# Multiplying mask and count on VectorE in both halves of a row, with four spill buffers

**Trace summary.** One profiled execution on the slowest core, in us unless ns is written; L12 is line 12 of the kernel. 1 busy time (PEld: TensorE's weight loads), 2 busy tenths in 40 slices (PEclk: granted clock), 3 DMA queues, 4 the chain that ended last, 5 costly groups with the idle time before them and its releaser, 6 DMA issues.

```text
span 711.6 us, 18759 instructions
## 1 busy us (share of the span) xinstructions
PE 681.2 (96%) x7632; PEld 357.0 (50%) x7632; DVE 465.8 (65%) x498; ACT 382.4 (54%) x676; POOL 23.8 (3%) x59
## 2 busy tenths in 40 slices
PE   7999999999999978689999999999999999999995
PEld 2455555555555544555565565544444444455553
DVE  3679999999999985442454645456146336468884
ACT  1165565565666544667777767624113323377773
POOL 1001010100001000000000000000000000000000
PEclk7799999999999998999999999999999999999998
DMA  9899999999999998479999999999999999645501
GB/s 275 351 415 389 423 408 428 402 420 409 392 425 406 428 381 342 193 238 334 329 365 342 353 337 344 372 383 382 386 397 429 419 399 403 225 162 174 197 2 74
DMA packets 35376, 240.77 MB, mean 338 GB/s; under 512 B 3904, under 2 KB 4224, under 8 KB 14464
## 3 DMA queue, kind: packets, MB, share of 16 engines
q1 hardware_dynamic: 29568, 226.95, 82.4%
q10 hardware_dynamic: 5760, 13.11, 4.7%
HBM read 225.63 MB, written 14.42 MB: 337 GB/s over the span
## 4 chain that ended last, share of the span: by engine, by line
PE 86%; DMA 7%; DVE 3%; ACT 3%; issue 1%; SPq 0%; ACTq 0%; DVEq 0%
PE psum L633 24%; PE psum L497 21%; PE psum L608 17%; PE psum L529 7%; PE psum L676 6%; DMA row_spill<-stage 5%; PE psum L680 5%; PE psum L526 3%; PE psum L481 1%; DMA w_bytes<-x_cols 1%; PE psum L577 1%; PE psum L473 1%; PE psum L586 1%; DVE halves L1033 1%; ACT stage L757 1%
## 5 line engine op out<-in xcount | busy, mean ns | idle before, releaser
L633 PE MATMUL psum<-adj,t 128*64 128x256 f32 (+1 forms) x1216 | 206.2, 447 | 1.4 <-ACT hT L806 1.4
L757 ACT ACTIVATE w_bytes<-psum,odd 128x512 f32 (+1 forms) x200 | 129.8, 686 | 91.5 <-PE psum L529 89.9
L497 PE MATMUL psum<-adj,e_now 128*64 128x512 f32 x640 | 169.7, 602 | 0.0
L929 DVE TENSOR_TENSOR_SCAN halves<-halves 128x1280 bf16<-128x1280 bf16 x48 | 137.0, 2854 | 1.7
L633 PEld LDWEIGHTS psum<-adj,t 128*64 128x64 f32 x1216 | 80.4, 137 | 63.5 <-issue 56.8
L608 PE MATMUL psum<-halves,hi_mid 128*64 128x512 bf16 x800 | 100.2, 380 | 1.6 <-DVE halves L1033 1.5
L1041 DVE TENSOR_SCALAR halves<-adj 128x2560 bf16<-128x2560 f32 x32 | 47.6, 1494 | 81.0 <-DMA adj<-adj_cols 44.1
L676 PE MATMUL psum<-halves,rest_w 128*64 128x256 bf16 x624 | 84.0, 285 | 2.6 <-issue 1.6
L680 PE MATMUL psum<-halves,rank_w 128*64 128x256 bf16 x640 | 85.4, 272 | 0.0
L526 PEld LDWEIGHTS psum<-minus_ident,halves 128*64 128x64 bf16 x960 | 54.4, 110 | 27.1 <-issue 20.5
L529 PEld LDWEIGHTS psum<-big_ident,halves 128*64 128x64 bf16 x960 | 54.1, 110 | 24.6 <-issue 24.6
(11 more groups left out here) (88 smaller groups left out, 639.2 us busy)
## 6 DMA issues: line engine op xcount, KB each, us to landing
adj<-adj_cols SPq DMA_DIRECT2D x80, 1280.0 KB, 8.6
adj<-adj_rows SPq DMA_DIRECT2D x64, 1280.0 KB, 8.8
t<-adj_rows SPq DMA_DIRECT2D x16, 1280.0 KB, 8.9
adj<-w_spill SPq DMA_DIRECT2D x8, 1280.0 KB, 5.9
w_spill<-hi_mid ACTq DMA_DIRECT2D x16, 320.0 KB, 8.5
w_spill<-stage ACTq DMA_DIRECT2D x16, 320.0 KB, 8.5
row_spill<-stage ACTq DMA_DIRECT2D x8, 320.0 KB, 6.8
adj<-row_spill SPq DMA_DIRECT2D x2, 1280.0 KB, 7.2
```

Of the source, the lines that this page charges most:

```text
L497: last = nc.tensor.matmul(bank(c // 2)[low_row:low_row + D, :], e_now[:, r, :], a_slot(j % A_RING)[:, k * CHUNK:(k + 1) * CHUNK], start=fi ...
L633: last = nc.tensor.matmul(bank(H_BANK)[upper * D:(upper + 1) * D, c0:c1], t[:, UNIT * g + b, :], adj[:, g % RING, b * CHUNK + c0:b * CHUNK ...
L757: nc.scalar.activation(to, bank(turn_bank(i, n, last_tile)), ACT.Relu, bias=odd[:, int(SINGLE[half]):int(SINGLE[half]) + 1])\
L929: scanned = nc.vector.tensor_tensor_scan(scan, odds, evens, start, ALU.add, ALU.add)
```

**Starting point.**

| | before |
|---|---|
| median of three runs | 714.6 us |
| profiled execution | 713.57 us, span 711.6 us |
| TensorE busy | 681.2 us, 96% |
| VectorE busy | 465.8 us, 65% |
| ScalarE busy | 382.4 us, 54% |
| share of the chain: transfers `row_spill<-stage` | 5% |
| 165 to 195 us: TensorE, VectorE busy | 29.87, 28.27 of 30 us |
| 165 to 195 us: granted clock, transfers | 1.00, 406 GB/s, engines' share 1.00 |
| 255 to 270 us: TensorE busy, granted clock | 8.55 of 15 us, 0.88 |

**Computes.**

```python
def layer0(x, adj):                      # e: x times small weights, per node
    h = adj @ (adj.T @ e)
    return layernorm(h) * gamma + beta + x
def layer1(x, adj):
    support = x @ weight
    mask = (adj != 0).astype(support.dtype)
    rank = jnp.cumsum(mask, axis=1)
    deg = rank[:, -1:]
    k = jnp.minimum(deg, 100.0)
    pos = rank - (deg - k)
    w = mask * jnp.where(pos > 0, 0.5 ** (k - pos), 0.0)
    return w @ support + bias
x = layernorm(x + layer0(x, adj))
x = layernorm(x + layer1(x, adj))
```

**Modification.** VectorE multiplies mask and count in both halves, and both multiplications come after the second scan of the row. Every block is turned by one pair of products. The spilled rows go through four staging buffers, two of them in `low`, each with a semaphore of its own. `INSERT` stays as it was.

```diff
-SINGLE = (False, True)
+SINGLE = (True, True)
...
+        low_bytes = low[:, :, :].rearrange("p b d -> p (b d)").bitcast(U8)
+        row_stages = [stage[:, 0, :], stage[:, 1, :], low_bytes[:, 0:WIDE], low_bytes[:, WIDE:2 * WIDE]]
...
-                    to = stage[:, half, n * CHUNK:(n + 1) * CHUNK]
-                    if n == 0 and m >= 2 * SPILL_ROW + 2:
-                        act.wait_ge(row_spilled, 16 * (m - 2 * SPILL_ROW - 1))
+                    to = row_stages[m % 4][:, n * CHUNK:(n + 1) * CHUNK]
+                    if n == 0 and m >= 2 * SPILL_ROW + 4:
+                        act.wait_ge(row_spilled[m % 4], 16 * ((m - 2 * SPILL_ROW) // 4))
...
-            def count_rows(body, i, half):
+            def mask_row(body, i, half):
...
                     dve.wait_ge(rows_turned, TURNS * (m - 1))
-                    if not half and not SINGLE[1]:
-                        dve.wait_ge(row_counts, m)
...
+            def scan_row(body, i, half):
+                m = 2 * SCANNED * body + (2 * i + half)
                 dve.wait_ge(row_masks, m + 1)
                 if half:
-                    dve.wait_ge(row_counts, m)
+                    dve.wait_ge(row_scans, m)
...
-                scanned = nc.vector.tensor_tensor_scan(scan, odds, evens, start, ALU.add, ALU.add)
-                if not SINGLE[half]:
-                    scanned.then_inc(row_counts, 1)
-                    return
-                scanned.then_inc(row_scans, 1)
-                dve.wait_ge(row_scans, SCANNED * body + i + 1)
+                nc.vector.tensor_tensor_scan(scan, odds, evens, start, ALU.add, ALU.add).then_inc(row_scans, 1)
+
+            def count_masks(body, i, half):
+                m = 2 * SCANNED * body + (2 * i + half)
...
+                dve.wait_ge(row_scans, m - half + 2)
                 nc.vector.tensor_tensor(two[:, :, cols], two[:, :, cols],
                                         scan.unsqueeze(1).to_broadcast([P, 2, PAIRED]), ALU.mult)\
                     .then_inc(row_counts, 1)
+
+            def count_row(body, i):
+                for half in range(2):
+                    mask_row(body, i, half)
+                    scan_row(body, i, half)
+                for half in range(2):
+                    count_masks(body, i, half)
```

More of the change, by code:

```diff
@@ L247, in adjacency_layers @@
         row_counts = sem("row_counts")
-        row_spilled = sem("row_spilled")
+        row_spilled = [sem(f"row_spilled{i}") for i in range(4)]
         rows_turned = sem("rows_turned")
@@ L375, in _ @@
                 sp.wait_ge(spill, 16 * FULL * UNITS // len(stages))
-            sp.wait_ge(row_spilled, 16 * 2 * (ROWS - SPILL_ROW))
+            for spill in row_spilled:
+                sp.wait_ge(spill, 16 * 2 * (ROWS - SPILL_ROW) // 4)
             for n in range(2 * (CHUNKS - RESIDENT)):
@@ L742, in spill_row @@
                 act.wait_ge(row_bytes, TURNS * (m + 1))
-                nc.scalar.dma_start(row_flat[m // 2 - SPILL_ROW, m % 2, :, :], stage[:, m % 2, :].bitcast(F32))\
-                    .then_inc(row_spilled, 16)
+                nc.scalar.dma_start(row_flat[m // 2 - SPILL_ROW, m % 2, :, :], row_stages[m % 4].bitcast(F32))\
+                    .then_inc(row_spilled[m % 4], 16)
             def write_row_byte(body, i, n, row=None, last_tile=False):
@@ L834, in chunk_b @@
                         if first and place < 2 and g < len(stages):
-                            act.wait_ge(row_spilled, 16 * 2 * (ROWS - SPILL_ROW))
+                            act.wait_ge(row_spilled[place], 16 * 2 * (ROWS - SPILL_ROW) // 4)
                         if not (first and g < len(stages)):
@@ L919, in count_rows @@
                     .then_inc(row_masks, 1)
+            def scan_row(body, i, half):
+                m = 2 * SCANNED * body + (2 * i + half)
                 dve.wait_ge(row_masks, m + 1)
                 if half:
-                    dve.wait_ge(row_counts, m)
+                    dve.wait_ge(row_scans, m)
                 scan = halves[:, SCAN_0 + PAIRED * half:SCAN_0 + PAIRED * half + PAIRED]
                 odds = halves[:, ODD_0 - 1 + PAIRED * half:ODD_0 - 1 + PAIRED * half + PAIRED]
-                evens = halves[:, cols]
+                evens = halves[:, PAIRED * half:PAIRED * half + PAIRED]
                 start = halves[:, SCAN_0 + PAIRED - 1:SCAN_0 + PAIRED] if half else COUNT_0
-                scanned = nc.vector.tensor_tensor_scan(scan, odds, evens, start, ALU.add, ALU.add)
-                if not SINGLE[half]:
-                    scanned.then_inc(row_counts, 1)
-                    return
-                scanned.then_inc(row_scans, 1)
-                dve.wait_ge(row_scans, SCANNED * body + i + 1)
+                nc.vector.tensor_tensor_scan(scan, odds, evens, start, ALU.add, ALU.add).then_inc(row_scans, 1)
+            def count_masks(body, i, half):
+                m = 2 * SCANNED * body + (2 * i + half)
+                cols = slice(PAIRED * half, PAIRED * half + PAIRED)
+                scan = halves[:, SCAN_0 + PAIRED * half:SCAN_0 + PAIRED * half + PAIRED]
+                dve.wait_ge(row_scans, m - half + 2)
                 nc.vector.tensor_tensor(two[:, :, cols], two[:, :, cols],
@@ L944, in _ @@
             dve.wait_ge(consts_made, CONSTS_FIRST)
-            count_rows(0, 0, 0)
+            mask_row(0, 0, 0)
+            scan_row(0, 0, 0)
             dve.wait_ge(inputs_in, 16 * 3)
@@ L967, in _ @@
                     .then_inc(e_step, 1)
-            count_rows(0, 0, 1)
+            mask_row(0, 0, 1)
+            scan_row(0, 0, 1)
+            for half in range(2):
+                count_masks(0, 0, half)
             for i in range(1, SCANNED):
-                for half in range(2):
-                    count_rows(0, i, half)
+                count_row(0, i)
             with dve.Fori(1, BODIES) as body:
                 for i in range(SCANNED):
-                    for half in range(2):
-                        count_rows(body, i, half)
+                    count_row(body, i)
             a, b_ = (n[:, :, :] for n in norm)
```

**Effect.** Slower: a run takes 13.3% more time than it did.

The changed kernel takes 810.0 us (median of four runs, 809.58 to 810.25) against 714.2 us for the kernel before; the ratio is 1.133, 95% interval 1.129 to 1.138. The forecast was 760 us with a range of 738 to 784: the direction held, the size did not.

What follows compares the result with a forecast made beforehand. It took waits between VectorE and TensorE in the first pass as the bound, 40.5 us per turn of the loop. Sum: 714.6 + 60 (order) - 20 (buffers) + 5 (clock) = 760 us, range 738 to 784.

Steps and rivals of the forecast that it cites:

- the order on VectorE: First pass: first half's multiplication comes after both scans; the next row's first mask waits for TensorE's turning; 8.6 us more per turn.
- The ring: First pass, per row: VectorE's 10.2 us, then exposed turning; 40.5 us per turn of the loop, 60 us counted over 24 rows.
- the forecast's terms: First-pass loop, per row: 10.2 us of VectorE work plus turning of 2.0, 2.8 and 4.5 us for the three rows.
- its 0.7 us for handovers: First-pass loop: about 0.7 us per turn for handovers between engines, included in the 40.5 us.
- the clock's term: First pass: TensorE waits some 4 us a row; granted clock averaged 0.88 in the stretch where it idled; 5 us added.
- VectorE's extra work: First pass: one more multiplication of 1.49 us a row, 4.5 us a turn, where only 1.8 of 31.9 us are free.
- The forecast's bare cost of VectorE: Strongest way to not slower: 34.9 us a turn, 24 more in all, total about 702 us; faster 0.04, within 0.5% 0.03.
- The saved products: First half of a row on TensorE: 20 pairs instead of 40, saving about 1.1 us a row, 3.4 us a turn.
- The four buffers: Row spills, last turn: most waits go; together 5% of the chain, 36 us, of which 20 us counted as gain.

**Why the direction was right and the size wrong.**

**The main cause is the order on VectorE.** The first half's multiplication comes after the second half's scan, and the next row's first mask waits until TensorE has turned that first half. So VectorE's 10.2 us (mask, scan, mask, scan, multiplication) and TensorE's turning stand one after the other from row to row of the 24. With the same work on both engines, but the first half's product written to a place of its own right behind its scan, the kernel took 724.0 us instead of 810.0: 86.0 of the 109.5 us that lie between the changed kernel and the kernel before with four staging buffers (700.5 us). Order and place were changed together there. The kernel before with nothing changed but TensorE told of the first half only after the second scan took 792.6 us, 78.1 more than the 714.4 beside it.

**The ring was forecast rightly and counted a little short.** A ring is here a circle of waits: VectorE's next row waits for TensorE's turning, and that for VectorE's product. The forecast gave 40.5 us per turn of the loop at full clock, 8.6 more than before, and took 60 us for the pass. With TensorE kept busy through its waits, and so at full clock, a turn is 41.0 us and the kernel takes 771.5 us: 71.0 more than the 700.5 us of the kernel before with four buffers. The three rows of such a turn take 12.6, 13.3 and 15.1 us, where the forecast's terms, without its 0.7 us for handovers, give 12.2, 13.0 and 14.7. The forecast then lost time twice: 8.6 us times 8 turns is 69, and not about 65, and it took off 5 more because the first and last rows were to lie in part outside the ring. Nearly all eight turns pay in full (9.1 us times 8 is 73).

**The step that failed is the clock's term: 5 us forecast, 38.5 measured.** The forecast saw that TensorE would wait some 4 us a row (the trace has 4.06, 4.11 and 4.08) and knew a stretch with a granted clock of 0.88 on average, but took that mean (TensorE was busy 8.55 of the 15 us), and did not work out what the lower level does inside the ring. Behind such a wait the clock is at the lower of its two levels, 1.2 instead of 2.4 GHz (granted clock 0.50 from 184 to 186 us, right behind the wait of 4.06 us): in four of every six rows the next four products with `e` take 1.71 us, not 0.86, and a group of turning 0.43, not 0.22. In the other two rows, whose waits were 3.55 and 4.12 us, the slow stretch begins during the first four products, which take 1.0 and 1.2 us. The trace of the kernel before had the price already, in its chain, behind a wait of 6.07 us in the last turn:

```profile
269.94 1.71 PE psum L497 x4
```

The slow products stand just where VectorE waits, so the time they lose lengthens the ring: 46.1 instead of 41.0 us per turn, 5.1 times 8 = 41 us. With 3.4 us of idle products ahead of each such wait 0.4 to 0.5 us of it was left, the granted clock was 1.00, and 810.0 - 771.5 = 38.5 us came back. Off the ring the lower clock cost little: in the kernel with the product in a place of its own TensorE waited up to 2.8 us too, and its granted clock was 0.95 from 70 to 214 us, but VectorE's masks waited for it 0.9 us in the whole first pass. The Trainium skill's "TensorE: Matmul & The Clock Gate", section "HAM oscillation — how this bites in real kernels", describes a loop in which the wait in each tile lets the clock fall, so that every tile starts slow; the trace here agrees, with 1.71 us behind the wait and 0.86 us a little later in the row.

**VectorE's extra work costs what its rows say.** One more multiplication of 1.49 us a row makes VectorE's own work 34.9 us a turn of the loop, where 31.9 was the pace. With the first half's product in its own place, and so without the ring, the turn was 35.8 us, as VectorE also has short gaps between its instructions, and the kernel was 23.5 us above the one with four buffers alone. That is less than 8 times 3.9 us, 31 us: in the last turn the kernel with four buffers alone loses 4.0 us to a wait of its own. The forecast's bare cost of VectorE, 24 us in all, comes so close in part by luck, as its turn of 34.9 us was short by 0.9. The Trainium skill's "VectorE: DVE Perf Modes", section "The perf-mode tier table", gives 1224 ns for a bf16 `tensor_tensor` of 2048 elements; scaled to 2560 that is an estimate of 1.53 us, and the trace, 1.49 us, agrees.

**The saved products bring nothing that these runs show.** 20 pairs of products fewer per row take work from TensorE, which now idles. Even without the ring VectorE sets the pace, at 724.0 us.

**The four buffers are worth 13.9 us, not 20.** Alone they brought 714.4 to 700.5 us, 8 to 15 us by the interval of the ratio; what they are worth in the changed order was not measured. The forecast started from 36 us of transfers of spilled rows in the chain of waits, which was an upper bound: with four buffers, in the last turn VectorE still waits 4.0 us for a turning, and behind the last row another 9.1 us.

The terms as measured: 714.4 - 13.9 + 71.0 + 38.5 = 810.0 us. They add up by construction, as each is the step from one kernel to the next: four buffers, the new order at full clock, the lower clock. The forecast fell 50 us short, 33.5 by the clock, 11.0 by the ring and 6.1 by the buffers.

**What to carry to other kernels.**

Before a cheap step is moved from one engine to another, draw the ring of waits between the two: which instruction of the next round waits for the other engine's use of this one's result, and how much work lies between result and reuse. When a result made early moves behind other work, compare the slack: here 5.8 us of VectorE work hid the turning before and 1.5 us after. Where the ring makes TensorE wait some 4 us each round, as here, price its first products after the wait at the lower clock, from a row behind such a wait and not from a mean over a stretch; and put a result where it doesn't have to wait for its neighbour, if a place is free in this stage.

**What was not expected of the hardware.**

Equal waits did not always have equal effects on the clock. In the kernel with the product in a place of its own, TensorE's timeline has two waits of 2.73 us:

```profile
128.27 0.75 PE L534 MATMUL psum<-minus_ident,halves 128*64 128x128 bf16 x16 [2.73 <-DVE halves L946]
128.80 1.93 PE L502 MATMUL psum<-adj,e_now 128*64 128x512 f32 x4
...
164.13 0.64 PE L534 MATMUL psum<-minus_ident,halves 128*64 128x128 bf16 x16 [2.73 <-DVE halves L946]
164.59 1.03 PE L502 MATMUL psum<-adj,e_now 128*64 128x512 f32 x4
```

After the first, four products took 1.93 us (granted clock 0.58 from 128 to 132 us); after the second 1.03 us (1.00 from 164 to 167 us). What makes the difference was not tried. In the changed kernel the pattern was regular instead: the six row times of two turns of the loop, 13.3, 15.4, 16.7, 14.2, 14.9 and 17.7 us, repeat to 0.02 us. And work that computes nothing made a kernel 38.5 us faster.
